# Where the blocks of a weight mean are loaded and summed in an attention and ternary feed-forward layer

### What is the reference?

```python
xn = layernorm(x)
q = xn @ w_dq.T @ w_uq.T
k, v = split(xn @ w_dkv.T @ w_ukv.T)
attn = softmax(causal(q @ k.T / sqrt(128)))          # 16 heads of 128
out = (attn @ v) @ w_out.T

def weight_quant(w):                                  # ternary
    scale = clip(mean(abs(w)), 1e-5)                  # one number for each weight matrix
    return clip(round(w / scale), -1, 1) * scale
def act_quant(x):
    scale = 127 / clip(max(abs(x), axis=-1), 1e-5)
    return clip(round(x * scale), -128, 127) / scale
def bitlinear(x, w): return act_quant(x) @ weight_quant(w).T

ffn = bitlinear(silu(bitlinear(xn, w_gate)) * bitlinear(xn, w_up), w_down)
y = x + out + ffn                                     # d_model 2048, d_ffn 8192
```

### What does the change do?

It sums four blocks more in the query stage's list (22), loads the first four into token buffers as they come free at the end of the front, and ScalarE sums them between the latent's last evictions. VectorE's list has 77 loaded blocks and three more (gate 0, up 0, gate 1) that it sums from the buffers in which they wait for their own use; gate 1 is loaded earlier. ScalarE has 32 blocks in attention, at four halves a head in three of four heads. The semaphores of the attention output's and of the result's stores are merged.

```diff
--- before.py
+++ after.py
@@ -60,12 +60,16 @@
 NITEM = len(ALL_ITEMS)
 LAST_FILL = ITEM_NO["v", HN - 1, 7]
 
-NU, NV, NS = 18, 80, 36
-NG = 3 * FH - NU - NV - NS
-V_FIRST, S_FIRST, G_FIRST = NU, NU + NV, NU + NV + NS
+NU, NV, NS = 22, 77, 32
+KEPT = (0, FH, 1)
+STREAMED = [k for k in range(3 * FH) if k not in KEPT]
+U_BLOCKS, V_BLOCKS = STREAMED[:NU], STREAMED[NU:NU + NV]
+S_BLOCKS, G_BLOCKS = STREAMED[NU + NV:NU + NV + NS], STREAMED[NU + NV + NS:]
+NG = len(G_BLOCKS)
+assert min(G_BLOCKS) >= 2 * FH
 V_RING, S_RING = 4, 5
 V_AFTER = (1, 2, 4, 5, 7, 8, 10, 11, 13, 14, 15)
-S_AFTER = (5, 11, 17, 23, 29)
+S_AFTER = ((6, 13, 20, 28), (5, 11, 17, 23, 29))
 XR = 6
 LAG = 7
 EVAC_AT = [j + (1 if j < 8 else 2 if j < 12 else 3) for j in range(NKC)]
@@ -145,7 +149,8 @@
     xqi = at("xqi", [128, D], I16, 100)
     xqt = at("xqt", [128, D], BF16, 104)
     xqf = at("xqf", [128, 2, FD, 128], F16, 196)
-    usum = tuple(at("usum%d" % i, [128, D], F32, kb) for i, kb in enumerate((52, 164, 172)))
+    U_SLOT = (0, 1, 2) + tuple(3 + u % 3 for u in range(NU - 3))
+    usum = tuple(at("usum%d" % i, [128, D], F32, kb) for i, kb in enumerate((152, 196, 44, 52, 164, 172)))
     svr = at("svr", [128, V_RING, D], F32, 108)
     ssr = tuple(at("ssr%d" % i, [128, 1024], F32, kb) for i, kb in enumerate((158, 162, 166, 170, 200)))
     sgb = at("sgb", [128, 2, D], F32, 182)
@@ -208,14 +213,14 @@
                                                sem("xq_sc"), sem("xqr_s"), sem("xq_v"))
     xt_mm, xt_v, xqs_o = sem("xt_mm"), sem("xt_v"), (sem("xqs_o0"), sem("xqs_o1"))
     qp_mm, qp_ev = sem("qp_mm"), sem("qp_ev")
-    p_in, p_u = tuple(sem("p_in%d" % i) for i in range(3)), sem("p_u")
+    p_in, p_u = tuple(sem("p_in%d" % i) for i in range(6)), sem("p_u")
     v_in, p_v = tuple(sem("v_in%d" % i) for i in range(V_RING)), sem("p_v")
     s_in, p_s = tuple(sem("s_in%d" % i) for i in range(S_RING)), sem("p_s")
     pg_in, p_g, sd_v, sd_t = (sem("pg_in0"), sem("pg_in1")), sem("p_g"), sem("sd_v"), sem("sd_t")
     kv_mm, kv_ev = sem("kv_mm"), sem("kv_ev")
     sc_mm, ex_s, pv_mm = sem("sc_mm"), sem("ex_s"), sem("pv_mm")
     rc_v, nr_v, vo_v, t0_v, qc_v = sem("rc_v"), sem("nr_v"), sem("vo_v"), sem("t0_v"), sem("qc_v")
-    op_mm, ao_v, ao_o = sem("op_mm"), sem("ao_v"), tuple(sem("ao_o%d" % i) for i in range(4))
+    op_mm, ao_v, st_o = sem("op_mm"), sem("ao_v"), tuple(sem("st_o%d" % i) for i in range(4))
     wo_in = tuple(sem("wo_in%d" % i) for i in range(6))
     xqf_in, sc_v, sg_v, sg_mm, sg_row = (sem("xqf_in"), sem("sc_v"), sem("sg_v"),
                                                sem("sg_mm"), sem("sg_row"))
@@ -233,7 +238,7 @@
     d_in, dt_s, dq_v = (sem("d_in0"), sem("d_in1")), sem("dt_s"), sem("dq_v")
     d1_mm, d2_mm, ym_v, yx_v, y_v = sem("d1_mm"), sem("d2_mm"), sem("ym_v"), sem("yx_v"), sem("y_v")
     xa_in = (sem("xa_in0"), sem("xa_in1"))
-    y_o, y_l = tuple(sem("y_o%d" % i) for i in range(4)), sem("y_l")
+    y_l = sem("y_l")
 
     scale_blocks = [w[k] for w in (wg_d, wu_d, wd_d) for k in range(FH)]
 
@@ -290,17 +295,17 @@
                         ).then_inc(xqs_o[it % 2], 16)
 
         def load_sum(u):
-            if u == 0:
-                e.wait_ge(xn_s, NKC)
-            elif u == 1:
+            if u < 4:
+                e.wait_ge(xn_s, NKC - 3 + u)
+            elif u < 6:
                 e.wait_ge(dkv_mm, NKC)
-            elif u >= 3:
+            else:
                 e.wait_ge(p_u, u - 2)
-            e.dma_start(out=usum[u % 3][:], in_=scale_blocks[u]).then_inc(p_in[u % 3], 16)
+            e.dma_start(out=usum[U_SLOT[u]][:], in_=scale_blocks[U_BLOCKS[u]]).then_inc(p_in[U_SLOT[u]], 16)
 
         load_own(0)
         load_own(1)
-        for u in range(3):
+        for u in range(7):
             load_sum(u)
         load_own(2)
         load_own(3)
@@ -308,9 +313,9 @@
             load_own(it)
             store_own(it - 4)
         for it in range(4, NQT):
-            load_sum(it - 1)
+            load_sum(it + 3)
             store_own(it)
-        for u in range(7, NU):
+        for u in range(11, NU):
             load_sum(u)
         e.wait_ge(qp_mm, 2 * QCD)
 
@@ -333,15 +338,15 @@
                 e.wait_ge(kv_ev, ITEM_NO["v", 11, 7])
                 load_gate(0)
                 load_up(0)
+                load_gate(1)
             if b >= V_RING:
                 e.wait_ge(p_v, 2 * (b - V_RING + 1))
-            e.dma_start(out=svr[:, b % V_RING, :], in_=scale_blocks[V_FIRST + b]).then_inc(v_in[b % V_RING], 16)
+            e.dma_start(out=svr[:, b % V_RING, :], in_=scale_blocks[V_BLOCKS[b]]).then_inc(v_in[b % V_RING], 16)
         e.wait_ge(p_v, 2 * NV)
         e.wait_ge(xqs_o[0], 64)
         e.wait_ge(xqs_o[1], 64)
         e.dma_start(out=xqfm.ap().rearrange("p t f c -> p t (f c)"), in_=xqs_d.rearrange("t p c -> p t c")
                     ).then_inc(xqf_in, 16)
-        load_gate(1)
         e.wait_ge(kv_ev, LAST_FILL)
         load_up(1)
         for n in range(2, FH):
...
@@ -438,7 +443,7 @@
         for n in range(QCD + FD):
             load_query_weight(n)
             if n == 10:
-                e.wait_ge(xn_s, NKC)
+                e.wait_ge(p_u, 3)
                 load_kv_weight(0)
         e.wait_ge(qp_mm, 2 * (QCD + FD))
         e.wait_ge(p_u, NU)
@@ -450,17 +455,17 @@
                 e.wait_ge(xqs_o[1], 64)
             if i >= S_RING:
                 e.wait_ge(p_s, i - S_RING + 1)
-            e.dma_start(out=ssr[i % S_RING][:], in_=scale_blocks[S_FIRST + b][:, 1024 * half:1024 * half + 1024]
+            e.dma_start(out=ssr[i % S_RING][:], in_=scale_blocks[S_BLOCKS[b]][:, 1024 * half:1024 * half + 1024]
                         ).then_inc(s_in[i % S_RING], 16)
             if i in (9, 26, 43):
                 load_kv_weight(1 + i // 17)
         e.wait_ge(pv_mm, NT * HN)
         for j in range(2):
-            e.dma_start(out=sgb[:, j, :], in_=scale_blocks[G_FIRST + j]).then_inc(pg_in[j], 16)
+            e.dma_start(out=sgb[:, j, :], in_=scale_blocks[G_BLOCKS[j]]).then_inc(pg_in[j], 16)
         for n in range(1, FH + 1):
             if n + 1 < NG:
                 e.wait_ge(p_g, n)
-                e.dma_start(out=sgb[:, (n + 1) % 2, :], in_=scale_blocks[G_FIRST + n + 1]).then_inc(pg_in[(n + 1) % 2], 16)
+                e.dma_start(out=sgb[:, (n + 1) % 2, :], in_=scale_blocks[G_BLOCKS[n + 1]]).then_inc(pg_in[(n + 1) % 2], 16)
             if n == NG + 2:
                 e.wait_ge(p_g, NG)
                 for oc in range(4):
...
@@ -498,6 +503,10 @@
         def abs_full(k, buf, ready, n, done):
             e.wait_ge(ready, n)
             e.activation(out=buf, in_=buf, func=AF.Abs, accum_out=acc_col(k)).then_inc(done, 1)
+
+        def abs_early(u):
+            slot = U_SLOT[u]
+            abs_full(U_BLOCKS[u], usum[slot][:], p_in[slot], 16 * (U_SLOT[:u].count(slot) + 1), p_u)
 
         e.wait_ge(c_set, 5)
         e.activation(out=auxs[:, 15:16], in_=cpool[:, 0:1], func=AF.Exp)
@@ -518,6 +527,8 @@
                 dkv_evac(i - 6)
         for d in range(NKC - 5, NKC):
             dkv_evac(d)
+            if d < NKC - 1:
+                abs_early(d - NKC + 5)
         for it in range(NQT):
             c = slice(it, it + 1)
             e.wait_ge(xo_ld[it % 2], 16 * (it // 2 + 1))
@@ -530,15 +541,15 @@
                 e.wait_ge(xq_v, it)
             e.activation(out=xqi[:], in_=xnq[:], func=AF.Identity, scale=scq[:, c]).then_inc(xqr_s, 1)
             if 1 <= it < 4:
-                abs_full(it - 1, usum[(it - 1) % 3][:], p_in[(it - 1) % 3], 16 * ((it - 1) // 3 + 1), p_u)
-        for u in range(3, NU):
-            abs_full(u, usum[u % 3][:], p_in[u % 3], 16 * (u // 3 + 1), p_u)
+                abs_early(it + 3)
+        for u in range(7, NU):
+            abs_early(u)
 
         def abs_half(i):
             b, half = divmod(i, 2)
             e.wait_ge(s_in[i % S_RING], 16 * (i // S_RING + 1))
             buf = ssr[i % S_RING][:]
-            e.activation(out=buf, in_=buf, func=AF.Abs, accum_out=acc_col(S_FIRST + b, half)).then_inc(p_s, 1)
+            e.activation(out=buf, in_=buf, func=AF.Abs, accum_out=acc_col(S_BLOCKS[b], half)).then_inc(p_s, 1)
 
         pk = 0
         for h in range(HN):
@@ -550,7 +561,7 @@
                     e.wait_ge(pv_mm, n - 3)
                 e.activation(out=ptile[:, n % 4, q0:512], in_=banks[3 + n % 3][:, q0:512], func=AF.Exp, scale=SCALE,
                              bias=EXPB).then_inc(ex_s, 1)
-                if t in S_AFTER and pk < 2 * NS:
+                if t in S_AFTER[h % 4 == 0] and pk < 2 * NS:
                     abs_half(pk)
                     pk += 1
         assert pk == 2 * NS
@@ -592,7 +603,7 @@
                 tern_up(1)
             if 1 <= st < NG + 1:
                 n = st - 1
-                abs_full(G_FIRST + n, sgb[:, n % 2, :], pg_in[n % 2], 16 * (n // 2 + 1), p_g)
+                abs_full(G_BLOCKS[n], sgb[:, n % 2, :], pg_in[n % 2], 16 * (n // 2 + 1), p_g)
             if st >= 1:
```

(35 more changed lines are left out.)

### What does the profiler show before the change?

How to read it: one execution, slowest core, us unless ns; L and a number is a source line. 1 busy time by engine, 2 the same in 40 slices (tenths; PEclk the granted TensorE clock), 3 DMA queues, 4 the chain that set the end, 5 groups by cost and what they waited for, 6 DMA issues and landing times.

```text
span 2196.3 us, 42069 instructions; the slowest of 8 cores (2188.8 to 2196.3 us)
## 1 busy us (share of the span) xinstructions
PE 2139.5 (97%) x13596; PEld 1127.4 (51%) x13596; DVE 1400.7 (64%) x1999; ACT 1324.1 (60%) x1593; POOL 131.9 (6%) x248
## 2 busy tenths in 40 slices
PE   4999999999999999999999999999999999999998
PEld 3554445777677775444444444444444444444443
DVE  6973535888788878777777777777766544322221
ACT  4663424778777777777777777777734454332220
POOL 0000010001000000000000000000001000000000
PEclk9999999999999999999999999999999999999999
DMA  9886999999899966999999999999759987955561
GB/s 275 250 233 152 236 245 275 279 286 277 278 300 277 286 210 229 321 305 304 304 304 305 304 311 299 306 303 301 231 161 243 277 298 264 306 213 200 199 210 43
DMA packets 93327, 571.13 MB, mean 260 GB/s; under 512 B 10626, under 2 KB 10626, under 8 KB 35266
## 3 DMA queue, kind: packets, MB, share of 16 engines
q1 hardware_dynamic: 59074, 398.81, 55.3%
q0 software_dynamic: 34048, 169.62, 28.9%
HBM read 547.42 MB, written 48.23 MB: 271 GB/s over the span
## 4 chain that ended last, share of the span: by engine, by line
PE 96%; DMA 1%; DVE 1%; issue 1%; ACT 1%; DVEq 0%; SPq 0%; ACTq 0%
PE pp L1302 35%; PE pp L1432 14%; PE pp L1171 8%; PE pp L1266 5%; PE pp L1217 5%; PE pp L1422 5%; PE pp L1368 5%; PE pp L1213 5%; PE pp L1142 4%; PE pp L1242 3%; PE pp L1240 2%; DMA xr<-xk 1%; PE pp L1441 1%; PE pp L1129 1%; PE pp L1244 1%
## 5 line engine op out<-in xcount | busy, mean ns | idle before, releaser
L551 ACT ACTIVATE ptile<-pp 128x512 bf16<-128x512 f32 x576 | 304.6, 562 | 129.1 <-PE pp L1242 53.1
L1302 PE MATMUL pp<-xqfm,tw 128*128 128x512 f16 x1024 | 241.9, 379 | 0.1
L1302 PE MATMUL pp<-tsum,ws 128*128 128x512 f16 x1024 | 241.9, 379 | 0.0
L1302 PE MATMUL pp<-xqfm,ws 128*128 128x512 f16 x1024 | 231.6, 379 | 0.0
L618 ACT ACTIVATE td2i<-dst,thr 128x2048 int16<-128x2048 f32 x48 | 96.1, 2002 | 209.4 <-PE pp L1432 159.9
L1266 PE MATMUL pp<-vg,ptile 128*128 128x129 bf16 x2112 | 215.2, 220 | 4.6 <-issue 3.2
L721 DVE TENSOR_REDUCE accTw<-svr 128x1 f32<-128x1024 f32 x160 | 193.3, 1208 | 0.0
L1266 PEld LDWEIGHTS pp<-vg,ptile 128*128 128x128 bf16 x2112 | 153.9, 98 | 68.2 <-issue 11.7
L997 DVE TENSOR_SCALAR td<-td2i 128x2048 bf16<-128x2048 int16 x48 | 33.3, 694 | 215.0 <-ACT td2i L618 214.9
L567 ACT ACTIVATE twi<-gst,thr 128x2048 int16<-128x2048 f32 x63 | 126.1, 2002 | 69.7 <-PE pp L1302 68.9
L1432 PE MATMUL pp<-hqa,td 128*128 128x512 bf16 x748 | 163.4, 379 | 1.7 <-DVE hst L1074 1.7
(11 more groups left out here) (181 smaller groups left out, 3455.4 us busy)
## 6 DMA issues: line engine op xcount, KB each, us to landing
gst<-wgt SPq DMA_DIRECT2D x64, 1024.0 KB, 8.8
ust<-wut SPq DMA_DIRECT2D x64, 1024.0 KB, 10.2
dst<-wdt SPq DMA_DIRECT2D x64, 1024.0 KB, 5.4
sgb<-wdt POOLq DMA_DIRECT2D x58, 1024.0 KB, 8.3
svr<-wgt SPq DMA_DIRECT2D x46, 1024.0 KB, 13.4
svr<-wut SPq DMA_DIRECT2D x34, 1024.0 KB, 9.4
xr<-xk SPq DMA_DIRECT2D x32, 1024.0 KB, 10.2
ssr<-wut POOLq DMA_DIRECT2D x60, 512.0 KB, 11.2
```

The costliest lines, as they stand in the source:

```text
L551: e.activation(out=ptile[:, n % 4, q0:512], in_=banks[3 + n % 3][:, q0:512], func=AF.Exp, scale=SCALE, bias=EXPB).then_inc(ex_s, 1)
L1302: mm = e.matmul(out=banks[bank_no], lhsT=weights[:, fc, :], rhs=tokens[:, :, fc, :], start=(start and fc == 0), stop=(fc == 7), skip_group ...
```

### What were the times without the change?

| what | before |
|---|---|
| median of 3 runs | 2197.5 us (2195.31 to 2347.99) |
| the profiled execution's own time | 2197.86 us |
| its span on the slowest core (all: 2188.8 to 2196.3) | 2196.3 us |
| TensorE busy | 2139.5 us, 97% |
| VectorE, ScalarE busy | 1400.7 us, 64%; 1324.1 us, 60% |
| chain that ended last | PE 96%, DMA 1%, DVE 1%, issue 1%, ACT 1% |
| HBM read | 547.42 MB |
| granted TensorE clock, by core | 0.997 to 0.998 |

### What happened to the run time?

About level: a run takes 0.33% more time than it did.

The kernel with the change took 2204.61 us (median of 10 runs, lowest 2203.36), the kernel before 2198.76 (median of 10, lowest 2195.31). The ratio is 1.0033, 95% interval [1.0023, 1.0043]: 0.33% slower by the ratio, some 7 us. The prediction was 2196.7 us with a range up to 2201.5. In a part of all executions, here and in the experiments, some cores ran at a lower clock; all of them count in the medians, and the ratios leave out those that were over about 1% longer for it.

What follows compares the result with a forecast made beforehand. The prediction took TensorE to bound the kernel before and after the change. It summed -1.5 us in attention and +0.7 at the query stage's end to -0.8 us on 2197.5, giving 2196.7 us, range 2192.5 to 2201.5.

Steps and rivals of the forecast that it cites:

- Taking gate 1 earlier and summing three blocks from the gate and up buffers changes nothing on TensorE, as VectorE does the same 160 halves in the same places.: VectorE's sums: earlier gate 1 and three blocks summed from buffers leave its 160 halves in place, costing TensorE nothing.
- The DMA engines are nearly idle at the front's end, and a sum fits into each gap of ScalarE: Front's end: DMA engines have room for four blocks; a 2.1 us sum fits each 2.86 us gap between latent evictions.
- One block more in the full query stage costs 0 to 1.5 us at its end: Query stage's end: an extra block costs about 4 to 5 us against 3.7 us of slack, so zero to 1.5 us.
- The strongest way to the slower side is that the early loads land late and hold the evictions, which gives 2205 us: Front's end: late loads hold evictions and own-token chain some 5 us, last sum 3 us past its slack: 2205 us.
- Attention gives back at most 1.2 us of ScalarE's and some of the issue time: Attention: fewer ScalarE halves and DMA blocks give back at most 1.2 us plus some of 3.2 us issue; -1.5 us counted.
- the forecast of a small gain: Whole kernel: -1.5 us in attention and +0.7 at the query stage's end, together -0.8 us on 2197.5.

### Why was the prediction wrong?

The main cause of the loss: the change issues three 1 MB loads (gate 0, up 0, gate 1) within some 2.5 us on the queue that also feeds VectorE's ring of four buffers. The next ring block then took 20.0 to 26.2 us to land on the eight cores, and its sum was due 17.0 to 17.1 us after its issue. VectorE waited 3.0 to 9.1 us, and TensorE behind it 2.1 to 8.3 us, once, on every core. With the same three loads issued two ring blocks apart the kernel took 2195.45 us in place of 2204.61, and on no core did TensorE wait over 1.3 us at once for VectorE. That isolates the burst: these loads are later as well, but moving the whole burst later, to a place between the last two of the spread loads, left waits of up to 4.9 us on VectorE and 3.3 us on TensorE.

- *Taking gate 1 earlier and summing three blocks from the gate and up buffers changes nothing on TensorE, as VectorE does the same 160 halves in the same places.* This is the step that failed: it put at nothing what measured up to 8.3 us of TensorE's wait. The sums are the same, but when their data lands was not asked. The trace of the kernel before held the answer: behind its burst of two loads a ring block took 13.6 to 18.6 us to land, and its sum was due after 17 to 18. That the waits were short there (1.7 us of VectorE on one core of eight) says nothing of the slack: two further cores had 0.9 and 1.2 us left. A third load in the kernel before made the slowest ring landings 3.9 us longer on average and the wait appeared (0.2 to 5.1 us on VectorE), with the rest of the change absent. In the change, moving that load back to its old place, with one block more in the ring in its stead, left 0 to 3.3 us.
- *The size of the loss* has three parts. The third load is worth some 4 us of landing. The place of the burst is worth another 3: VectorE's list of loaded blocks is three shorter and the burst is placed from its end, so it comes three ring blocks earlier; with these three given back the same burst had slowest landings of 20.9 us on average and not 23.8, and its sums were due about 1 us later. And TensorE's clock: on the core whose wait was 8.3 us, attention took 500.94 us, on the one with 2.1 us it took 491.37. Of those 9.6 us, 6.2 are wait and 1.6 is time called issue. The rest, 1.8, fits the stretch after the wait, in which the granted clock was 0.50 to 0.63 and 40 matmuls ran in 5 us in place of some 60; that is an estimate, and no run isolates it. The Trainium skill, TensorE: Matmul & The Clock Gate, Part 1, says that idleness of the array throttles it to half rate and that activity releases it; the trace agrees, with 0.50 in the window in which the wait ends and 1.00 within ten us of its end.
- *The DMA engines are nearly idle at the front's end, and a sum fits into each gap of ScalarE:* right. Four sums ended with 0.97 us left before each next eviction.
- *One block more in the full query stage costs 0 to 1.5 us at its end:* right at its lower end. The slack there stayed at 3.6 to 4.4 us on the two cores read, and attention began at 355.5 us in place of 355.0 on average.
- *The strongest way to the slower side is that the early loads land late and hold the evictions, which gives 2205 us:* this did not happen. That the figure is near the measured 2204.61 us is chance, as the time was lost late in attention, some 580 us after the front's end, on loads that this path does not name.
- *Attention gives back at most 1.2 us of ScalarE's and some of the issue time:* half right. With the loads spread, attention took 489.8 us on average in place of 492.0. TensorE's issue idle fell from 3.7 to 1.9 us a core, but its waits for ScalarE stayed at 1.3 us, though it had 64 half sums there in place of 72. Why the issue idle follows the smaller traffic was not tested. The whole kernel was then 0.16% faster than before, interval 0.07 to 0.25%, so the forecast of a small gain holds for the change without its burst, with a larger gain (some 3.5 us) than the 0.8 us forecast.

Left open: why the early place has longer landings. The burst came just as VectorE's sums took up again in a head, and the DMA engines had been nearly idle just before it (a share of 0.10 from 735 to 736 us on the slowest core, where the burst began at 736.1), but no run separates that from the other cores' loads.

### What carries over to other kernels?

A load that is moved earlier costs nothing by itself only if what stands behind it in the same queue can wait. Before adding it, subtract the landing time of the next block from the time until its use, and do not go by the wait that the profile shows: a ring without a wait can have 1 us left. Large loads that are not urgent go between the urgent ones singly. A sum that is not urgent may also be better placed behind an eviction that TensorE needs; no run here tried that.

### What did the runs show of the hardware?

- Loads that are queued together land one behind another, and the last of them late. On the slowest core of the kernel after, a ring block issued at 735.7, before the burst, took 9.3 us; those issued at 740.5, 745.6, 751.4 and 757.1 took 26.2, 24.6, 21.4 and 18.1, and so landed in the order of their issue: the backlog of one burst delayed four blocks in a row, though the DMA engines moved 240 to 363 GB/s in every 5 us from 740 to 775. The Trainium skill, DMA: Bandwidth & Descriptors, Queues, rings and completion order, says that each DMA engine takes the descriptors of a ring in their order and goes round between the rings of its queues. These landings agree with the order; no run here isolates the going round.
- The same program waited very differently on the eight cores. The ring block behind the burst took 24.3 to 26.2 us to land on cores 1, 2, 5 and 7 (VectorE's wait 7.2 to 9.1 us) and 20.0 to 22.9 us on the others (3.0 to 5.8 us). The metric is the slowest core, so the longest of eight waits counted.
